# Seven-point convolution in a four-layer network: streams two ahead, late weights at the layer's end, streams of the later two heads rounded by VectorE

## Chip, cores and metric

The kernel runs on the 8 cores of one Trainium2 chip. Each core computes one of the eight images by itself; the cores exchange nothing. The metric is the device time of the slowest core in microseconds. Before the change it is 512.91 us, the median of 3 runs (511.71 to 514.36).

## What is computed

The reference runs four layers on an image of 96 channels and 56x56 pixels. The change lies in the first, the convolutional attention:

```python
qkv = einsum('oc,bchw->bohw', w_qkv, x) + b_qkv          # x is group-normalised; 3 heads of 32 channels
qk = concatenate([q * scale, k], axis=1)                  # 64 channels per head
attn = conv(qk, w_dm, 7x7, padding 3) + b_dm + bias_table # 49 logits per pixel and head
attn = softmax(attn, axis=2)
out = sum(vw * attn[:, :, None], axis=3)                  # 7x7 window of v, weighted
out = einsum('oc,bchw->bohw', w_proj, out) + b_proj       # x = x + out
```

## The kernel before

Layer 0 takes the first 223 us of the profiled execution. For each of 3 heads it does the following.

**Queries.** TensorE projects q and k in four chunks (`queries`, L508), ScalarE copies them to the tile `qk` (`qk_out`); for head 0 VectorE copies two of the four chunks.

**Streams.** The 7x7 convolution is computed along x by interpolation through seven points (HALF_POINT, ONE, MINUS_ONE, TWO, MINUS_TWO, ZERO, INFINITY). For each point VectorE forms a sum of columns of `qk` (`sums`; point ONE also fills the tile `lag`, from which the later points are made), ScalarE rounds it into `stream_high` (`streams`, L649), and VectorE subtracts that from the sum to give `stream_low` (L757). Seven points of three heads are streams 0 to 20. In head 0 the taps are transformed and split in the same way: `short_taps` on ScalarE (L687), the low part on VectorE (L827).

**Convolutions.** `convolve` (L529) issues 24 matmuls per point (12 for INFINITY) of 392 columns, three for each pair of weight and stream tiles. The last four points of head 2 are done in two halves of 196 columns. These are runs 0 to 24. ScalarE or VectorE then folds the result into `logit`: ScalarE for HALF_POINT, ONE and TWO; VectorE for MINUS_ONE and MINUS_TWO (two combinations of L753 and four additions of L859) and for ZERO and INFINITY (one addition, L865).

**Softmax.** TensorE transposes the logits (`turn`, L544), VectorE subtracts the maximum (`shift`, L877 and L878), ScalarE takes the exponential, VectorE sums and divides (`normalise`, L889 to L892), in two halves ("steps") of the image.

**Gather.** SP stores the probabilities to DRAM (L467) and loads them back as a banded matrix into the tile `band` (L480), seven DMAs per step; TensorE multiplies the band by v (`gather`, L570). The band of a step may be loaded only when the matmuls of the other step's gather before it are through. At the end `project` (L583) and an addition on VectorE.

**Late weights.** `late_weights` prepares weights of later layers: some 40 small instructions of VectorE and two square roots of ScalarE. Its inputs, 1154 KB, are loaded at the start into the second half of the tile `band` (`area[1]`). GpSimd clears that half only after the late weights are through (`late_used`); SP waits for both halves to be cleared before it loads the first band. The first half holds the taps until the last of them is rounded.

The order of all this is one list, `layer0_order`. Each engine walks the same list and does its own part of each entry, strictly in order. Stream r + AHEAD stands behind the convolution and the folding of run r, with AHEAD = 4. The PSUM banks are given out in the order of the same list.

Of the kernel before, what the change touches and what calls it, by code (L numbers as in the profile page):

```python
# [31 lines left out]
MC = 7  # L32
# [226 lines left out]
SUM_SLOTS = 11  # L259
AHEAD = 4  # L260
WHOLE = 3
# [3 lines left out]
SCALE = {HALF_POINT: 32 / 45, ONE: -1 / 3, MINUS_ONE: 1 / 9, TWO: 1 / 36, MINUS_TWO: -1 / 60}  # L265
TAP_SCALE = {ZERO: -1 / 2}


# [16 lines left out]
def layer0_order():  # L285


    last = NH - 1
    order = [("queries", 0), ("streams", 0), ("values", 0)] + [("streams", n) for n in range(1, AHEAD)]
    for r, (h, p, q0, n) in enumerate(RUNS):  # L290
        step = (r - FULL_RUNS) // (POINTS - WHOLE) if r >= FULL_RUNS else None
        if p == ONE and h < last:
            order += [("queries", h + 1)]
        order += [("convolve", r)]
        if r == 0:
            order += [("values", 1)]
        if h and p == 0:
            order += [("turn", h - 1, i) for i in range(STEPS)] + [("normalise", h - 1, i) for i in range(STEPS)]
        if h >= 2 and p == ONE:
            order += [("gather", h - 2, 1)]  # L300
        if 0 < h < last and p == ZERO:
            order += [("gather", h - 1, 0)]
        if step == 0 and p == FIRST_GATHER:
            order += [("gather", last - 1, 0)]
        if step == 1 and p == WHOLE:
            order += [("turn", last, 0), ("normalise", last, 0)]
        if step == 1 and p == SECOND_GATHER:
            order += [("gather", last - 1, 1)]
        if r + AHEAD < NH * POINTS:
            order += [("streams", r + AHEAD)]  # L310
        if r == POINTS:
            order += [("late_weights", 0)]
    order += [("turn", last, 1), ("normalise", last, 1)]
    for step in range(STEPS):
        order += [("gather", last, step)] + [("project", NH, step, j) for j in range(2)]
    return order
# [6 lines left out]
def layer0_products():  # L323
    keys = ["gn", "gn_bias"]
    for stage, h, *at in layer0_order():
        if stage == "queries":
            keys += [("qk", h, c) for c in range(4)]
        elif stage == "values":
            keys += [("v", k) for k in VALUES[h]]
        elif stage == "convolve":  # L330
            keys += [("conv", h)]
        elif stage == "project":
            keys += [("proj", i) for i in sevenths(*at)]
        elif stage == "turn":
            keys += [("tr", h, 2 * at[0]), ("tr", h, 2 * at[0] + 1)]
        elif stage == "gather":
            keys += [("av", h, yb, k) for yb in blocks(at[0]) for k in range(2)]
    return keys + ["rest"]


def layer0(nc, s, x_in, consts):
# [4 lines left out]
    with ExitStack() as ctx:  # L346
# [22 lines left out]
        slots += [second[:, :, :].rearrange("p r v -> p (r v)")[:, 0:TAP_COLS]]  # L369
        late, at = area[1], width(LATE)  # L370
        f = parts_of(late, LATE)
        tmp1, tmp2 = late[0:C + 1, at:at + 2 * HF], late[0:C, at + 2 * HF:at + 2 * HF + 3 * C + 4]
        heads = s.xn
# [29 lines left out]
        with nc.Block(no_gpsimd_drain=True) as block:  # L403
            @block.gpsimd
            def _(pool):
# [25 lines left out]
                nc.gpsimd.memset(area[0][0:PR, :], 0.0).then_inc(cleared, 1)  # L431
                pool.wait_ge(late_used, 1)
                nc.gpsimd.memset(area[1][0:PR, :], 0.0).then_inc(cleared, 1)
# [3 lines left out]
            def _(sp):  # L437
# [6 lines left out]
                sp.dma_start(s.small_consts[:, OF_LAYER0:], consts["small"][:, OF_LAYER0:]).then_inc(late_loaded, 16)  # L444
                sp.dma_start(late[:, 0:width(LATE)], consts["late"]).then_inc(late_loaded, 16)


# [10 lines left out]
                for h in range(NH):  # L458
                    for step in range(STEPS):
                        first = image.offset + IMG_FIRST + 2 * step * W * IMG_STEP  # L460
                        sp.wait_ge(prob_ready, STEPS * h + step + 1)
                        if h:
# [20 lines left out]
            def _(pe):  # L483
# [17 lines left out]

                def queries(h):
                    for c in range(4):
                        key = ("qk", h, c)
                        if h or c:
                            take(pe, key)
                        for par in range(2):
                            last = nc.tensor.matmul(  # L508
                                ps(key)[64 * par:64 * par + 64, 0:MC * W], s.k["wqk0"][0:C + 1, 2 * HD * h:2 * HD * (h + 1)],
                                xrows[:, MC * c:MC * (c + 1), 1 - par, :], start=True, stop=True)  # L510
                        last.then_inc(filled(key), 1)

# [74 lines left out]
                for stage, h, *at in layer0_order():  # L587
                    if stage == "queries":
                        queries(h)
# [45 lines left out]
            def _(act):  # L635
# [22 lines left out]

                def qk_out(h):
                    for c in range(4) if h else (0, 2):  # L660
                        full(act, ("qk", h, c))
                        if h and c == 0:

                            act.wait_ge(qk_read, h)
                        for src, dst in placed(h, c):
                            last = copy(dst, src)
                        last.then_inc(emptied(("qk", h, c)), 1)

# [21 lines left out]
                def streams(n):  # L690
                    h, p = divmod(n, POINTS)
                    if h == 0:
                        short_taps(p)
                    act.wait_ge(stream_summed, n + 1)
                    if h:
                        full(act, ("conv", n - POINTS))
                    copy(stream[0][:, p, 1:NT - 1, :], summed_at(p)).then_inc(stream_rounded, 1)

                def phases_out(r):
# [26 lines left out]
                for stage, h, *at in layer0_order():  # L726
                    if stage == "queries":
                        qk_out(h)
                    elif stage == "values":
# [16 lines left out]
            def _(dve):  # L746
# [11 lines left out]

                def queries_out():

                    for c in (1, 3):
                        full(dve, ("qk", 0, c))
                        for src, dst in placed(0, c):
                            last = nc.vector.tensor_copy(dst, src)
                        last.then_inc(emptied(("qk", 0, c)), 1)

# [49 lines left out]
                def streams(n):  # L816
# [7 lines left out]
                    if h == 0:  # L824
                        dve.wait_ge(taps_rounded, p + 1)
                        for k in range(SEGMENTS[p]):
                            last = nc.vector.scalar_tensor_tensor(  # L827
                                out=short(1, p, k), in0=at_point[p][k], scalar=TAP_SCALE.get(p, 1.0),
                                in1=short(0, p, k), op0=ALU.mult, op1=ALU.subtract)
                        last.then_inc(taps_ready, 1)  # L830
                        if p == ONE:
                            two_sums()
                        elif p == MINUS_ONE:
                            minus_two_sums()
                    dve.wait_ge(stream_rounded, n + 1)
                    if h:
                        full(dve, ("conv", n - POINTS))
                    minus(stream[1][:, p, 1:NT - 1, :], summed_at(p), stream[0][:, p, 1:NT - 1, :]).then_inc(
                        streams_ready, 1)
# [58 lines left out]
                for stage, h, *at in layer0_order():  # L898
                    if stage == "queries" and h == 0:
                        queries_out()  # L900
                    elif stage == "streams":
# [5 lines left out]
                    elif stage == "normalise":  # L907
                        normalise(h, *at)
                    elif stage == "late_weights":
                        dve.wait_ge(late_loaded, 32)  # L910
                        late_weights(nc, s, dve, link, f, tmp1, tmp2, tmp8, var_ready, std_ready, late_used)
# [920 lines left out]
def late_layers(nc, s, x_out):  # L1832
# [328 lines left out]
    "fw1_2": (C, FF), "fw2_2": (128, NFT * C), "fw1_3": (C, FF), "fw2_3": (128, NFT * C),  # L2161
}


def width(shapes):
    return sum(cols for _, cols in shapes.values())
# [272 lines left out]
```

## Time and profile before

| | us |
|---|---|
| median of 3 runs | 512.91 |
| the profiled execution's own time | 513.43 |
| span of its slowest core, core 4 | 511.6 |
| PE, DVE, ACT busy in the span | 437.1, 297.5, 188.9 |
| layer 0 ends (layer 1's first instruction on VectorE) | 223.35 |

The profile is of one execution; all starts are counted from the beginning of the span on core 4. PE is TensorE, PEld its weight loads, DVE VectorE, ACT ScalarE, POOL GpSimd, SPq the queue of SyncE that issues DMAs. The duration of a matmul contains its way through the array, so matmuls follow each other more closely than their durations say; starts are to be compared.

### The profile page before, as it was taken

To read this page: it belongs to the slowest core of one execution; us is meant where nothing else is said; L and a number is where in the kernel's file an instruction comes from. 1 tells how busy PE (TensorE), PEld (TensorE's weight loads), DVE (VectorE), ACT (ScalarE), POOL (GpSimd) and SP (SyncE) were. 2 spreads that over 40 slices of the span, in tenths; PEclk is the share of its full clock that TensorE was granted. 3 is DMA by queue.
4 is the path that set the end of the run, shared out by engine and by line. 5 is a ranking of instruction groups with operands and counts; after the bars stand their busy time and mean duration, and the time that the engine had idled before them with its cause. 6 is when DMAs were issued, how large, how long until landed. Compare 5 with 4: busy or idle time off the path is not lost. (4 is left out here: it accounts for less than half of the span.)

```text
span 511.6 us, 7105 instructions; the slowest of 8 cores (501.1 to 511.6 us)
## 1 busy us (share of the span) xinstructions
PE 437.1 (85%) x2645; PEld 328.2 (64%) x2645; DVE 297.5 (58%) x608; ACT 188.9 (37%) x363; POOL 60.3 (12%) x44
## 2 busy tenths in 40 slices
PE   1776996985999778689999899899998998879983
PEld 1364883862876655344887576677668996759551
DVE  3796598888887554074233311944304331997697
ACT  4437414450551211124611011513412231796395
POOL 7410040040000000006220000040000000120021
PEclk9977997997999997899859779999999999999998
DMA  8900000215435464217690061004377742000002
GB/s 220 306 15 0 1 1 0 64 32 151 118 88 158 119 181 120 62 60 204 203 351 35 0 155 34 1 1 185 123 227 155 155 94 70 0 2 1 1 14 81
DMA packets 33289, 48.47 MB, mean 95 GB/s; under 512 B 5512, under 2 KB 29032, under 8 KB 32424
## 3 DMA queue, kind: packets, MB, share of 16 engines
q1 hardware_dynamic: 32232, 46.78, 32.6%
q10 hardware_dynamic: 1024, 1.25, 0.8%
q8 instruction: 21, 0.34, 0.3%
q14 instruction: 12, 0.10, 0.1%
HBM read 30.03 MB, written 17.99 MB: 94 GB/s over the span
## 5 line engine op out<-in xcount | busy, mean ns | idle before, releaser
L162 PE MATMUL psum<-small_consts 128*128 128x320 f32 x186 | 62.2, 483 | 13.3 <-DMA small_consts<-small_in 10.7
L529 PE MATMUL psum<-stream_high,wconv_high 128*98 128x392 f32 (+1 forms) x184 | 62.1, 338 | 6.6 <-DVE stream_low L757 6.6
L529 PE MATMUL psum<-stream_low,wconv_high 128*98 128x392 f32 (+1 forms) x184 | 61.2, 333 | 0.0
L529 PE MATMUL psum<-stream_high,wconv_low 128*98 128x392 f32 (+1 forms) x184 | 61.1, 332 | 0.0
L162 PEld LDWEIGHTS psum<-small_consts 128*128 128x128 f32 x186 | 37.3, 210 | 30.7 <-DMA small_consts<-small_in 10.7
L570 PE MATMUL psum<-band,vt 112*32 112x112 f32 (+6 forms) x312 | 40.4, 645 | 17.9 <-DMA band<-image 17.9
L570 PEld LDWEIGHTS psum<-band,vt 112*32 112x32 f32 x312 | 22.9, 137 | 35.1 <-issue 31.3
L529 PEld LDWEIGHTS psum<-stream_high,wconv_high 128*98 128x98 f32 x184 | 31.4, 171 | 13.2 <-DVE stream_low L757 7.2
L529 PEld LDWEIGHTS psum<-stream_low,wconv_high 128*98 128x98 f32 x184 | 31.5, 171 | 3.1
L529 PEld LDWEIGHTS psum<-stream_high,wconv_low 128*98 128x98 f32 x184 | 31.4, 171 | 3.3
L1887 POOL CAST hq<-act 128x448 fp8e5<-128x448 f16 x14 | 10.1, 723 | 154.0 <-DVE act L2091 123.4
L1757 DVE SCALAR_TENSOR_TENSOR hid<-psum,small_consts 128x384 f32<-128x384 f32 x28 | 15.6, 557 | 19.4 <-PE psum L1637 17.5
L649 ACT ACTIVATE xn<-psum 32x392 f32<-32x392 f32 x24 | 11.8, 490 | 37.5 <-PE psum L570 37.1
L859 DVE TENSOR_TENSOR logit<-logit,pair 98x392 f32<-98x392 f32 (+1 forms) x28 | 23.6, 877 | 0.7
L1721 ACT ACTIVATE rowf<-psum 128x512 f32<-128x512 f32 x21 | 12.5, 597 | 28.2 <-PE psum L1650 28.2
L1667 PE MATMUL psum<-colin,m 128*128 128x192 f32 x112 | 19.8, 329 | 2.5 <-DMA colin<-turn 2.5
L1637 PEld LDWEIGHTS psum<-small_consts,twice 97*128 97x128 f32 x112 | 18.5, 189 | 4.3 <-issue 4.3
L649 ACT ACTIVATE stream_high<-value 128x435 fp32r<-128x435 f32 x9 | 5.1, 567 | 42.8 <-DVE value L799 25.5
L1637 PE MATMUL psum<-small_consts,twice 97*128 97x192 f32 x112 | 19.3, 325 | 1.1 <-PEq L2250 1.1
L1667 PEld LDWEIGHTS psum<-colin,m 128*128 128x128 f32 x112 | 18.1, 190 | 3.2 <-issue 3.1
L1770 DVE TENSOR_SCALAR mirrored<-psum,small_consts 128x384 f32<-128x384 f32 (+1 forms) x14 | 8.4, 603 | 19.7 <-PE psum L1667 19.7
L1731 ACT ACTIVATE images<-psum 96x448 f32<-96x448 f32 (+1 forms) x15 | 7.8, 527 | 32.3 <-PE psum L1681 32.3
(290 smaller groups left out, 861.9 us busy)
## 6 DMA issues: line engine op xcount, KB each, us to landing
band<-image SPq DMA_DIRECT2D x30, 224.0 KB, 4.1
image<-prob SPq DMA_DIRECT2D x12, 392.0 KB, 4.5
turn<-rowf SPq DMA_DIRECT2D x6, 768.0 KB, 3.3
colin<-turn SPq DMA_DIRECT2D x12, 336.0 KB
m<-m_in SPq DMA_DIRECT2D x1, 3584.0 KB, 20.2
band<-image SPq DMA_DIRECT2D x12, 176.0 KB, 3.9
ma<-ma_in SPq DMA_DIRECT2D x1, 1624.0 KB, 23.2
band<-taps_in SPq DMA_DIRECT2D x1, 1372.0 KB, 13.0
```

Source lines behind the costliest of these rows:

```text
L162: nc.tensor.matmul(out[:, 0:WARM_COLS], s.k["ident"][:, :], s.small_consts[:, 0:WARM_COLS], start=True, stop=True)
L529: last = nc.tensor.matmul(ps(key)[0:2 * TAPS, 0:2 * pairs * QV], wconv[w][:, first:first + 2 * TAPS], rows if pairs == QC else rows[:, :, ...
L570: last = nc.tensor.matmul(ps(("av", h, yb, k))[at:at + HD, (lo - y0) * W:(hi + 1 - y0) * W], vt[:, p, HD * h:HD * h + HD], rhs, start=(i = ...
L649: return nc.scalar.activation(out, in_, ACT.Copy)
L859: last = nc.vector.tensor_tensor(out, out, as_logits(pair[0 if o % 2 else 1], r), ALU.add)
L1637: last = nc.tensor.matmul(ps(key)[:, e * HF:(e + 1) * HF], w, k["w1f"][0:C + 1, :], start=True, stop=True)
L1667: last = nc.tensor.matmul(ps(key)[:, e * HF:(e + 1) * HF], k["m2"][:, f * 128:(f + 1) * 128], colin[n % R][:, 2 * i + e, :], start=True, s ...
L1721: nc.scalar.activation(rowf[n % R][:].rearrange("p n h -> p (n h)")[:, 512 * i:512 * (i + 1)], ps(("dft1", n, i)), ACT.Copy).then_inc(empt ...
L1731: nc.scalar.activation(images[n % R][:, i:i + count, :, :].rearrange("p f h x -> p (f h x)"), ps(key)[0:C, 0:count * 2 * RP], ACT.Copy).th ...
L1757: nc.vector.scalar_tensor_tensor(out=hid[n % R][:, 2 * i:2 * i + 2, :], in0=ps(key)[:, 0:2 * HF].rearrange("p (n h) -> p n h", h=HF), scal ...
L1770: folded = nc.vector.tensor_scalar(other, ps(mirror)[:, o:o + count * HF], 0.0, k["sign"][:, :], ALU.max, ALU.mult)
L1887: nc.gpsimd.tensor_copy(hq[n % 2][:, on_pool, :], act1[n % 2][:, on_pool, :], saturate=False).then_inc(hq_pool, 1)
```

## The change

Four edits, all in layer 0.

1. AHEAD goes from 4 to 2. Stream r + 2 stands directly behind the convolution and folding of run r (and behind the turns, where there are some). The two normalisations of a head stand behind the first and the second of the next streams, no longer both in one place.
2. The four chunks of queries of the next head stand one each ahead of the convolutions of ONE, MINUS_ONE, TWO and MINUS_TWO; they stood together ahead of ONE. In head 0 ScalarE's rounding of the taps moves too: those of ZERO, INFINITY and ONE are rounded behind stream 0, the others one stream ahead of their own.
3. Late weights stand at the end of the layer, behind the last normalisation. Their inputs are loaded late, by two DMAs ahead of the store of head 2's first probabilities, into the tiles `lag` and `qk`; GpSimd clears both halves of `band` directly one after the other.
4. In heads 1 and 2 VectorE rounds the stream itself, by a copy.

The diff, cut to its core; its second-to-last part (`def streams`) is ScalarE's, the last is VectorE's:

```diff
-AHEAD = 4
+AHEAD = 2
+ROUNDED = [HALF_POINT, ZERO, INFINITY, ONE, MINUS_ONE, TWO, MINUS_TWO]
...
-    order = [("queries", 0), ("streams", 0), ("values", 0)] + [("streams", n) for n in range(1, AHEAD)]
+    order = [("queries", 0, c) for c in range(4)] + [("streams", 0), ("values", 0), ("streams", 1)]
...
-        if p == ONE and h < last:
-            order += [("queries", h + 1)]
+        if h < last and ONE <= p <= MINUS_TWO:
+            order += [("queries", h + 1, p - ONE)]
...
-            order += [("turn", h - 1, i) for i in range(STEPS)] + [("normalise", h - 1, i) for i in range(STEPS)]
+            order += [("turn", h - 1, i) for i in range(STEPS)]
+        if r + AHEAD < NH * POINTS:
+            order += [("streams", r + AHEAD)]
+        if h and p < STEPS:
+            order += [("normalise", h - 1, p)]
...
-        if r + AHEAD < NH * POINTS:
-            order += [("streams", r + AHEAD)]
-        if r == POINTS:
-            order += [("late_weights", 0)]
-    order += [("turn", last, 1), ("normalise", last, 1)]
+    order += [("turn", last, 1), ("normalise", last, 1), ("late_weights", 0)]
...
-        late, at = area[1], width(LATE)
+        late = [tile[:, :, :, :].rearrange("p r e u -> p (r e u)") for tile in (lag, qk)]
...
                 nc.gpsimd.memset(area[0][0:PR, :], 0.0).then_inc(cleared, 1)
-                pool.wait_ge(late_used, 1)
                 nc.gpsimd.memset(area[1][0:PR, :], 0.0).then_inc(cleared, 1)
...
-                sp.dma_start(late[:, 0:width(LATE)], consts["late"]).then_inc(late_loaded, 16)
...
+                        if (h, step) == (NH - 1, 0):
+                            sp.wait_ge(streams_ready, NH * POINTS)
+                            cut = width(FIRST_LATE)
+                            sp.dma_start(late[0][:, 0:cut], consts["late"][:, 0:cut]).then_inc(late_loaded, 16)
+                            sp.dma_start(late[1][:, 0:rest], consts["late"][:, cut:]).then_inc(late_loaded, 16)
...
                 def streams(n):
                     h, p = divmod(n, POINTS)
-                    if h == 0:
-                        short_taps(p)
+                    if h:
+                        return
+                    if n == 0:
+                        short_taps(HALF_POINT)
                     act.wait_ge(stream_summed, n + 1)
-                    if h:
-                        full(act, ("conv", n - POINTS))
                     copy(stream[0][:, p, 1:NT - 1, :], summed_at(p)).then_inc(stream_rounded, 1)
+                    if n == 0:
+                        for point in (ZERO, INFINITY, ONE):
+                            short_taps(point)
+                    elif n <= TWO:
+                        short_taps(p + 1)
...
-                    dve.wait_ge(stream_rounded, n + 1)
-                    if h:
+                    if h == 0:
+                        dve.wait_ge(stream_rounded, n + 1)
+                    else:
+                        dve.wait_ge(stream_summed, n + 1)
                         full(dve, ("conv", n - POINTS))
+                        link(nc.vector.tensor_copy(stream[0][:, p, 1:NT - 1, :], summed_at(p)))
```

## Rows read from the trace of the kernel before

**Rows 1.** Stretch: length, PE, PEld, DVE, ACT, POOL busy (instructions), granted clock, DMA share, GB/s.

```profile
58.00:121.00 63.00, 50.77 (x264) 41.09 (x266) 53.27 (x102) 20.83 (x30) 12.18 (x2) 0.91 0.17 44
```

**Rows 2.** Timeline of TensorE: start, duration, line; in brackets idle time and its end.

```profile
39.20 2.19 PE L508 MATMUL psum<-x,small_consts 97*64 97x392 f32 x12
45.45 1.57 PE L508 MATMUL psum<-x,small_consts 97*64 97x392 f32 x4 [4.05 <-ACT logit L709]
...
82.75 2.51 PE L544 MATMUL psum<-small_consts,logit 98*112 98x98 f32 x14 [4.28 <-DVE logit L865]
...
120.83 6.95 PE L570 MATMUL psum<-band,vt 112*32 112x280 f32 x52 [6.72 <-DMA band<-image]
...
160.65 6.89 PE L570 MATMUL psum<-band,vt 112*32 112x280 f32 x52 [1.06 <-DMA band<-image]
...
177.08 6.88 PE L570 MATMUL psum<-band,vt 112*32 112x56 f32 x52 [2.93 <-DMA band<-image]
```

**Rows 3.** The same timeline: convolution matmuls after a pause, and 96 without one.

```profile
47.39 0.53 PE L529 MATMUL psum<-stream_low,wconv_high 128*98 128x392 f32 x1
...
50.66 0.53 PE L529 MATMUL psum<-stream_high,wconv_low 128*98 128x392 f32 x1
...
89.70 0.43 PE L529 MATMUL psum<-stream_high,wconv_high 128*98 128x392 f32 x1
...
107.74 0.35 PE L529 MATMUL psum<-stream_high,wconv_low 128*98 128x392 f32 x1
```

**Rows 4.** A stretch of the convolutions' line alone: length, PE, PEld, granted clock, DMA share, GB/s.

```profile
48.00:50.00 2.00, 2.00 (x7) 1.72 (x7) 0.50 0.00 0
```

**Rows 5.** Timeline of VectorE, columns as in rows 2.

```profile
68.19 1.16 DVE L753 SCALAR_TENSOR_TENSOR pair<-psum,pair 98x392 f32<-98x392 f32 x2
...
74.02 2.13 DVE L753 SCALAR_TENSOR_TENSOR lag<-qk 128x1392 f32<-128x1392 f32 x2
...
79.13 0.83 DVE L865 TENSOR_TENSOR logit<-logit,psum 98x392 f32<-98x392 f32 x1
...
82.40 0.61 DVE L757 TENSOR_TENSOR even<-lag 128x435 f32<-128x435 f32 x1
...
84.81 0.61 DVE L757 TENSOR_TENSOR stream_low<-value,stream_high 128x435 fp32r<-128x435 f32 x1 [0.64 <-ACT stream_high L649]
...
90.71 1.46 DVE L889 TENSOR_REDUCE stat<-prob 112x14 f32<-112x686 f32 x1 [0.54 <-ACT prob L724]
...
93.27 1.45 DVE L889 TENSOR_REDUCE stat<-prob 112x14 f32<-112x686 f32 x1
...
97.58 0.26 DVE L2266 TENSOR_SCALAR small_consts<-small_consts 128x192 f32<-128x192 f32 x1
...
109.17 1.16 DVE L753 SCALAR_TENSOR_TENSOR pair<-psum,pair 98x392 f32<-98x392 f32 x2
...
113.57 0.61 DVE L757 TENSOR_TENSOR lag<-lag 128x435 f32<-128x435 f32 x1
```

**Rows 6.** Timelines of GpSimd and VectorE where both work.

```profile
26.52 1.38 POOL L427 TENSOR_TENSOR band<-band 128x392 f32<-128x392 f32 x1
26.95 1.38 DVE L827 SCALAR_TENSOR_TENSOR wconv_low<-band,wconv_high 128x392 fp32r<-128x392 f32 x1
28.25 0.55 DVE L827 SCALAR_TENSOR_TENSOR wconv_low<-second,wconv_high 128x392 fp32r<-128x392 f32 x1
...
64.46 6.09 POOL L431 MEMSET band<- 112x7168 f32 x1 [36.55 <-DVE wconv_low L827]
70.16 0.61 DVE L857 TENSOR_SCALAR pair<-pair 98x392 f32<-98x392 f32 x1
71.57 0.36 DVE L857 TENSOR_SCALAR pair<-pair 98x392 f32<-98x392 f32 x1
...
105.84 6.09 POOL L433 MEMSET band<- 112x7168 f32 x1 [35.29 <-DVE small_consts L2299]
```

**Rows 7.** Timeline of SP's DMA queue: the band loads issued after a gather.

```profile
167.73 4.38 SPq L480 DMA_DIRECT2D band<-image  x7
```

More of the change, by code:

```diff
@@ L326, in layer0_products @@
         if stage == "queries":
-            keys += [("qk", h, c) for c in range(4)]
+            keys += [("qk", h, *at)]
         elif stage == "values":
@@ L369, in layer0 @@
         slots += [second[:, :, :].rearrange("p r v -> p (r v)")[:, 0:TAP_COLS]]
-        late, at = area[1], width(LATE)
-        f = parts_of(late, LATE)
-        tmp1, tmp2 = late[0:C + 1, at:at + 2 * HF], late[0:C, at + 2 * HF:at + 2 * HF + 3 * C + 4]
+        late = [tile[:, :, :, :].rearrange("p r e u -> p (r e u)") for tile in (lag, qk)]
+        rest = width(LAST_LATE)
+        f = {**parts_of(late[0], FIRST_LATE), **parts_of(late[1], LAST_LATE)}
+        tmp1, tmp2 = late[1][0:C + 1, rest:rest + 2 * HF], late[1][0:C, rest + 2 * HF:rest + 2 * HF + 3 * C + 4]
         heads = s.xn
@@ L500, in values, with queries @@
                         last.then_inc(filled(("v", k)), 1)
[L502 to L511, printed above, removed]
+                def queries(h, c):
+                    key = ("qk", h, c)
+                    if h or c:
+                        take(pe, key)
+                    for par in range(2):
+                        last = nc.tensor.matmul(
+                            ps(key)[64 * par:64 * par + 64, 0:MC * W], s.k["wqk0"][0:C + 1, 2 * HD * h:2 * HD * (h + 1)],
+                            xrows[:, MC * c:MC * (c + 1), 1 - par, :], start=True, stop=True)
+                    last.then_inc(filled(key), 1)
                 def convolve(r):
@@ L588, in _ @@
                     if stage == "queries":
-                        queries(h)
+                        queries(h, *at)
                     elif stage == "values":
@@ L657, in values_out, with qk_out @@
                             "p (i c) -> p i c", c=C)).then_inc(emptied(("v", k)), 1)
[L659 to L667, printed above, removed]
+                def qk_out(h, c):
+                    if h == 0 and c % 2:
+                        return
+                    full(act, ("qk", h, c))
+                    if h and c == 0:
+                        act.wait_ge(qk_read, h)
+                    for src, dst in placed(h, c):
+                        last = copy(dst, src)
+                    last.then_inc(emptied(("qk", h, c)), 1)
                 def gather_out(h, step):
@@ L691, in streams @@
                     h, p = divmod(n, POINTS)
-                    if h == 0:
-                        short_taps(p)
+                    if h:
+                        return
+                    if n == 0:
+                        short_taps(HALF_POINT)
                     act.wait_ge(stream_summed, n + 1)
-                    if h:
-                        full(act, ("conv", n - POINTS))
                     copy(stream[0][:, p, 1:NT - 1, :], summed_at(p)).then_inc(stream_rounded, 1)
+                    if n == 0:
[3 more added lines that the diff above has]
+                        short_taps(p + 1)
                 def phases_out(r):
@@ L727, in _ @@
                     if stage == "queries":
-                        qk_out(h)
+                        qk_out(h, *at)
                     elif stage == "values":
@@ L757, in minus, with queries_out @@
                     return nc.vector.tensor_tensor(out, a, b, ALU.subtract)
[L759 to L765, printed above, removed]
+                def queries_out(c):
+                    full(dve, ("qk", 0, c))
+                    for src, dst in placed(0, c):
+                        last = nc.vector.tensor_copy(dst, src)
+                    last.then_inc(emptied(("qk", 0, c)), 1)
                 def half_sums():
@@ L824, in streams @@
                     if h == 0:
-                        dve.wait_ge(taps_rounded, p + 1)
+                        dve.wait_ge(taps_rounded, ROUNDED.index(p) + 1)
                         for k in range(SEGMENTS[p]):
@@ L898, in _ @@
                 for stage, h, *at in layer0_order():
-                    if stage == "queries" and h == 0:
-                        queries_out()
+                    if stage == "queries" and h == 0 and at[0] % 2:
+                        queries_out(*at)
                     elif stage == "streams":
@@ L909, in _ @@
                     elif stage == "late_weights":
-                        dve.wait_ge(late_loaded, 32)
+                        dve.wait_ge(late_loaded, 48)
                         late_weights(nc, s, dve, link, f, tmp1, tmp2, tmp8, var_ready, std_ready, late_used)
@@ L2162 @@
 }
+FIRST_LATE = {n: LATE[n] for n in ("bn1", "bn2_row", "bn2", "fw1_2", "fw2_2")}
+LAST_LATE = {n: LATE[n] for n in ("fw1_3", "fw2_3")}
 def width(shapes):
```

## The prediction

> **What bounds the kernel now.** I read the cores' clocks first, then the stretches of layer 0, then TensorE's timeline for its pauses, then VectorE's, and last GpSimd's and SP's. The change touches nothing behind layer 0, so I carry its shift to the end unchanged.
>
> From 58 to 121 us VectorE is busy 53.3 of 63 us, and nearly all its idle time is round trips to ScalarE: ahead of a low stream it waits 0.64 us for the rounded one [rows 1, 5]. TensorE is busy 50.8 [rows 1]. So VectorE sets the pace in that stretch. TensorE's pauses name their causes: 4.05 us where ScalarE was late in reading a bank, since four chunks of queries stand in front of run 1; 4.28 us for the first transposes; 6.72 us for the first band [rows 2]. The last comes from the late weights: they take VectorE from 97.58 to 105.7, then GpSimd clears its half for 6.09 us, only then is the band issued [rows 5, 6]. From about 141 us on TensorE is the busier one, and from the gather at 160.65 on the layer is a rigid chain: a gather ends, SP issues the other step's band at once (167.73), and the next gather starts at 177.08, 9.5 us behind the end of the first [rows 2, 7]. So the question is how much earlier the gather that ends at 160.65 + 6.89 = 167.5 now ends.
>
> **Prices.** A full point is 24 matmuls; 96 ran from 89.70 to 107.74, so 0.19 each, 4.56 a point, 2.3 for INFINITY or (by columns) for a half point. After the pause of 4.05 us the pitch was (50.66 - 47.39)/10 = 0.327, at a granted clock of 0.50, which is 1.2 GHz [rows 2 to 4]; that held to about 51, some 5.5 us of work, 2.3 us lost. A chunk of queries is 0.6, two turns 2.51/2 = 1.25 at full clock, a gather 6.9 [rows 2]. On VectorE: folding MINUS_TWO 74.02 - 68.19 = 5.8, MINUS_ONE 113.57 - 109.17 = 4.4, ZERO or INFINITY 0.8; streams as they are now: TWO (and HALF_POINT) 84.81 + 0.61 - 82.40 = 3.0, ONE 79.13 - 74.02 = 5.1, the -1 and -2 points 1.8, ZERO and INFINITY 2.4 (counted in operations of 0.61 plus the wait); the shift of both steps from 85.4 to 90.17 is 4.75; one normalisation 93.27 - 90.71 = 2.56; late weights 8.1 up to GpSimd's release [rows 5, 6].
>
> **Part by part.**
>
> *Own rounding.* The copy is not in the trace. Its nearest row from below is the 98x392 TENSOR_SCALAR between SBUF tiles, 0.36; from above, the subtraction of the same 435 columns, 0.61 [rows 5, 6]. It replaces a wait of 0.64. I take 0.37 plus 0.05 for the chain's own wait: 0.2 gained per stream; with 0.61, nothing. ScalarE loses 14 roundings and is not on the path in either version. That VectorE no longer depends on how busy ScalarE is, I count at zero.
>
> But an operation of that fast kind collides with GpSimd. The TENSOR_SCALAR took 0.61 instead of 0.36 when it started at 70.16: GpSimd's clearing ended at 64.46 + 6.09 = 70.55, and 70.55 + 0.2 is its end. A two-input operation shows the same more plainly: it started at 26.95, GpSimd's ended at 27.90, and 27.90 + 0.43 is its end; the next took 0.55 [rows 6]. Now both halves are cleared back to back, 12.2 us from the last rounded tap, in which streams 7 and 8 are rounded. Clearing reads nothing, so I let only the copies wait, not VectorE's two-input operations.
>
> The Trainium skill says it more strongly: "SBUF — State Buffer", "SBUF: two separate sides", calls the pair of ports that VectorE and GpSimd share an exclusive lock, held for the whole instruction by whichever started first. "VectorE: DVE Perf Modes", "Mode 2×_2P", has fp32 copies between SBUF tiles use both ports. By these the copy waits to the clearing's end, as I assume; by the other reading of the row (it ran at single rate, 0.61) it would lose 0.25, and the sum would be that of the second rival.
>
> *Head 0.* The queries' first chunk starts at 39.20 and run 1 behind it at 39.8, not 46.95: 7 us early, no pause, no half clock. Run 2 ends at 49.5, run 3 at 54.7. But stream 4 now stands behind the folding of run 2: 49.5 + 4.4 + 2.2 (with the taps' low part) = 56.1, so TensorE pauses 1.4. Run 4 ends 60.7, run 5 at 65.2; stream 6 stands behind the folding of run 4: 60.7 + 5.8 + 2.4 = 68.9: a pause of 3.7, near the 4.05 after which the clock was halved; run 6 is 12 x 0.327 = 3.9, to 72.8. The clearing runs from 68.3 to 74.4 and on. Stream 7: 68.9 + 0.8 + 1.8 = 71.5, its copy waits to 74.4, ready 75.3. Run 7, partly at the low clock (+2), ends 81.9. Stream 8: 75.3 + 0.8 + 4.0 = 80.1, waits to 80.8, ready 81.8. Run 7 ended at 78.5 before: the 7 us are gone, and 3.4 more.
>
> *Head 1.* VectorE works without a break: shift from 82.5 to 87.3, stream 9 to 88.9, normalisation to 91.5, stream 10 to 94.3, normalisation to 96.8, folding of run 9 to 101.2, stream 11 to 102.8. TensorE: run 10 at 94.3, to 98.9, query chunk to 99.5, pause 3.3, run 11 from 102.8 with the 2.3 of half clock to 109.7, run 12 to 114.2. The band has long been there (the first step's probabilities come at 91.5; the load takes 9.5, and the store, which has no row here, would have to take 13 to matter), so the gather starts at 114.2, not 120.83: here the 8.1 us of late weights and GpSimd's 6.1 behind them show, 6.6 early in all.
>
> *Head 2.* Gather to 121.1, run 13 to 123.4; stream 15 stands behind its folding: 123.4 + 0.8 + 4.9 = 129.1. Run 15 to 133.7, gather to 140.5, run 16 to 145.1, run 17 to 147.4. Stream 18 behind the folding of run 16: 145.1 + 4.4 + 1.6 = 151.1: pause 3.7, half clock (+2.3), run 18 to 155.7, run 19 to 158.1, gather to 165.0. Before, streams 16 to 20 were ready by then and no such pause stood here. 167.5 - 165.0 = 2.5 early. Hand-overs between engines, left out above at four places on this path, cost about 0.25 each: 1.0. That leaves 1.5.
>
> *The end.* Late loads go out behind the band of head 2's other step, at about 172 in the old count, which is in flight to 177.08, and ahead of the store of head 2's first probabilities; 1154 KB. I charge 0.5 for what they delay; up to 3 if they hold up the band or the store, since the chain has no slack. Late weights (8.1 us) lie behind the last normalisation beside the gather and the band's load (VectorE idle), ScalarE's two roots ahead of its first read of the gather; the additions of the projection come some 2 us late, while TensorE waits for the last band anyway. Zero. If that cover were gone, 2.
>
> **Sum.** 1.5 - 0.5 = 1.0 gained; I add 0.5 for the first place, where the wait for ScalarE's busy stretches falls away. 1.5 us. The profiled execution took 513.43 around a span of 511.6, so 511.9; it lies 0.5 above the median, on which scale it is 512.91 - 1.5 = 511.4.
>
> **Rivals.**
>
> *A, the forecast*, 511.4, own range 508.5 to 514.
>
> *B, the copies don't wait for GpSimd* (or at single rate only): streams 7 and 8 are ready at 72.6 and 78.8, 3 us less: 508.4. For: only one row shows a wait for a clearing. Against: its end fits to 0.02, and the two-input row fits a wait too [rows 6].
>
> *C, GpSimd keeps the port* (slower than before). The second clearing has nothing to wait for; if it gets the port before the copy that waits, stream 7 comes at 81.4, stream 8 at 87.2, 5.4 later: 516.8. It decides as soon as one copy waits over 4 us longer than I assume. For: back-to-back instructions of GpSimd have no gap. Against: at 27.90 VectorE got in within the tenth in which GpSimd ended [rows 6], though nothing of GpSimd's stood behind.
>
> *D, the late loads cost the tail its 3 us*: 513.9. For: no slack between gather, band and gather. Against: the chain's transfers are short beside its gathers, and TensorE is at work for 6.9 us of it.
>
> *E, the clock isn't halved* at pauses of 3.3 to 3.7: two times 2.3 less: 506.8. For: all three are shorter than the only pause whose aftermath has a row, 4.05. Against: by little.
>
> *F, the edits do not act*: AHEAD could have no effect, were the streams early anyway. Excluded: each stream stands behind a folding on an in-order engine; it is inside A.
>
> **How the numbers follow.** Chances: A 0.40, B 0.22, C 0.15, D 0.13, E 0.10. A measurement of this kernel tells about 0.5%, 2.6 us, from no change. Faster than 510.3: A 0.10, B 0.19, E 0.09: 0.38. Within: A 0.26, B 0.03, C 0.02, D 0.08, E 0.01: 0.40. Slower: 0.22. The range of 506.0 to 516.5 leaves out half of C and the low end of E and B. Cases of both signs hold chances, so A's own range stands with it.
>
> **What would show it.** Run 1 starts at about 40. Pauses of 3 to 4 us stand ahead of runs 6, 11 and 18, each for a low stream, with the clock at 0.5 behind them. The copies of streams 7 and 8 take seconds of their own only while GpSimd clears: over 2 us and under 1; if both show 0.4 to 0.6, B holds. The first gather starts at about 114, the one at 160.65 now ends at 165 to 166. The forecast is wrong if the pauses ahead of runs 6, 11 and 18 are absent, or if the gather's end and the span's differ in their shift by over 1.5 us.

## The result: slower by 1.0%

The changed kernel takes 516.91 us, the median of 6 runs (516.32 to 519.38); the kernel before took 512.36 beside it. The ratio is 1.0099, with a 95% interval of 1.0071 to 1.0127: about 5 us slower, where 1.5 us faster was forecast. The measured time is that of rival C (516.8), just outside the range. All ratios, here and below, leave out executions in the chip's slower state; the medians keep them.

The profiled execution spans 517.1 us on its slowest core, again core 4; before it was 511.6. These are VectorE's and GpSimd's timelines there, at the point where the plan and the trace part (start, duration, line; in brackets the idle time before and what ended it):

```profile
70.13 0.56 DVE L835 SCALAR_TENSOR_TENSOR wconv_low<-band,wconv_high 128x392 fp32r<-128x392 f32 x1
...
73.32 0.61 DVE L762 SCALAR_TENSOR_TENSOR value<-even,value 128x435 f32<-128x435 f32 x1
73.97 9.17 DVE L848 CAST stream_high<-value 128x435 fp32r<-128x435 f32 x1
83.17 0.61 DVE L766 TENSOR_TENSOR stream_low<-value,stream_high 128x435 fp32r<-128x435 f32 x1
...
88.46 0.39 DVE L848 CAST stream_high<-value 128x435 fp32r<-128x435 f32 x1
...
112.09 0.61 DVE L848 CAST stream_high<-lag 128x435 fp32r<-128x435 f32 x1
...
70.81 6.08 POOL L433 MEMSET band<- 112x7168 f32 x1 [42.36 <-DVE wconv_low L835]
76.83 6.07 POOL L434 MEMSET band<- 112x7168 f32 x1
```

The new copy, the rounding of stream 7, takes 9.17 us. The same instruction takes 0.39 at 88.46. It starts 3.16 us into GpSimd's first clearing and ends at 83.14, which is 0.24 behind the end of the second (76.83 + 6.07 = 82.90). The second clearing starts without a gap; on this core VectorE does not get in between.

On others it does. The same execution on core 0 (GpSimd, then VectorE):

```profile
68.34 6.07 POOL L433 MEMSET band<- 112x7168 f32 x1 [41.56 <-DVE wconv_low L835]
74.35 6.33 POOL L434 MEMSET band<- 112x7168 f32 x1
...
71.49 3.16 DVE L848 CAST stream_high<-value 128x435 fp32r<-128x435 f32 x1
```

Here the copy ends at 74.65, 0.24 behind the first clearing, and the second clearing takes 0.26 longer. Cores 0, 2 and 7 show 3.14 to 3.16 us for this copy, cores 1, 3, 4, 5 and 6 show 9.15 to 9.17. On all eight it starts 3.15 to 3.18 us into the first clearing, so its start doesn't tell the two groups apart; what does is not shown. Counted from the start of run 0 on its own core, the third gather (the one that began at 160.65 before) ends at 135.8 to 136.4 us on the three cores and at 141.0 to 141.9 on the five. The time is that of the slowest core, so it is enough that some cores lose: core 4 is one of the five.

TensorE's timeline of core 4 shows what that costs:

```profile
71.51 0.64 PE L532 MATMUL psum<-stream_high,wconv_high 128*98 128x392 f32 x1 [3.71 <-DVE stream_low L766]
...
83.84 0.64 PE L532 MATMUL psum<-stream_high,wconv_high 128*98 128x392 f32 x1 [8.10 <-DVE stream_low L766]
84.28 0.53 PE L532 MATMUL psum<-stream_low,wconv_high 128*98 128x392 f32 x1
84.61 0.53 PE L532 MATMUL psum<-stream_high,wconv_low 128*98 128x392 f32 x1
```

Run 7 is held 8.10 us for the low stream, and then goes at the slow pitch of 0.33 that [rows 3] showed after a pause. The first gather starts at 121.6, not at 114.2 as forecast (before: 120.83, [rows 2]); the gather that began at 160.65 now begins at 165.5, and ends 4.8 us later than before; 1.1 of this lie ahead of run 0, which starts later on this core (30.45 against 29.38), though not on the median core (29.24 against 29.34). From there the rigid chain carries 4.8 to 5.5 us to the end of the layer.

### The profile page after: what moved, and what is told of

It is laid out like the page before. It is cut to its first block and busy times, and to the rows that moved or that the text cites. A ratio compares the mean times of both kernels' runs of the same rounds, so it can differ in the third digit from the quotient of the medians.

```text
span 517.1 us, 7089 instructions; the slowest of 8 cores (499.9 to 517.1 us)
## 1 busy us (share of the span) xinstructions
PE 441.4 (85%) x2645; PEld 329.6 (64%) x2645; DVE 311.6 (60%) x622; ACT 178.4 (35%) x347; POOL 59.5 (12%) x44
## 5 line engine op out<-in xcount | busy, mean ns | idle before, releaser
L532 PE MATMUL psum<-stream_high,wconv_high 128*98 128x392 f32 (+1 forms) x184 | 64.8, 352 | 23.5 <-DVE stream_low L766 23.5
L532 PE MATMUL psum<-stream_low,wconv_high 128*98 128x392 f32 (+1 forms) x184 | 63.3, 344 | 0.0
L532 PE MATMUL psum<-stream_high,wconv_low 128*98 128x392 f32 (+1 forms) x184 | 63.0, 343 | 0.0
L532 PEld LDWEIGHTS psum<-stream_high,wconv_high 128*98 128x98 f32 x184 | 33.0, 179 | 34.0 <-DVE stream_low L766 26.9
L573 PE MATMUL psum<-band,vt 112*32 112x280 f32 (+6 forms) x312 | 40.8, 648 | 10.4 <-DMA band<-image 10.4
L532 PEld LDWEIGHTS psum<-stream_high,wconv_low 128*98 128x98 f32 x184 | 33.1, 180 | 3.5
L532 PEld LDWEIGHTS psum<-stream_low,wconv_high 128*98 128x98 f32 x184 | 33.1, 180 | 3.1
L870 DVE TENSOR_TENSOR logit<-logit,pair 98x392 f32<-98x392 f32 (+1 forms) x28 | 21.8, 811 | 0.7
L1016 POOL MEMSET val<- 1x3136 f32 x1 | 2.7, 2706 | 156.4 <-DVE pooled L1308 156.4
L718 ACT ACTIVATE logit<-psum,small_consts 98x392 f32<-98x392 f32 x12 | 9.4, 947 | 29.7 <-PE psum L547 27.7
```

The costliest lines, as they stand in the source:

```text
L532: last = nc.tensor.matmul(ps(key)[0:2 * TAPS, 0:2 * pairs * QV], wconv[w][:, first:first + 2 * TAPS], rows if pairs == QC else rows[:, :, ...
L573: last = nc.tensor.matmul(ps(("av", h, yb, k))[at:at + HD, (lo - y0) * W:(hi + 1 - y0) * W], vt[:, p, HD * h:HD * h + HD], rhs, start=(i = ...
L718: last = nc.scalar.activation(phase(r, o), as_logits(ps(key), r), ACT.Identity, bias=s.k["bias0"][:, h:h + 1], scale=SCALE[p] / 2 ** o)
L870: last = nc.vector.tensor_tensor(out, out, as_logits(pair[0 if o % 2 else 1], r), ALU.add)
```

## The experiments

I held two theories. **Port theory:** an instruction of VectorE of the fast kind (a copy, cast or scaling between dense SBUF tiles, such as those of 0.36 to 0.39 us) that meets a clearing waits for the end of all clearings queued. By cores 0, 2 and 7 the word "all" is too strong: it can get in between, but need not. **Lookahead theory:** the loss comes from streams that stand behind a folding of two runs back, with TensorE pausing ahead of runs 6, 11 and 18. The kernels were timed in groups, each beside its own runs of the kernel before, so the ratios are to be compared; 1% is 5.1 us. Single instructions are those of the slowest core of the profiled execution, where no other core is named.

| kernel | median us | ratio to before | 95% interval |
|---|---|---|---|
| changed kernel | 516.9 | 1.0099 | 1.0071 to 1.0127 |
| e1_clear_early | 514.4 | 1.0056 | 1.0029 to 1.0083 |
| e2_act_7_8 | 506.5 | 0.9911 | 0.9877 to 0.9945 |
| e3_act_all | 510.6 | 0.9984 | 0.9951 to 1.0017 |
| e4_late_only | 515.9 | 1.0099 | 1.0063 to 1.0135 |
| e5_mid_clear | 512.3 | 1.0015 | 0.9987 to 1.0044 |
| e6_mid_act_7 | 508.0 | 0.9934 | 0.9896 to 0.9971 |
| e7_ahead3 | 501.7 | 0.9796 | 0.9752 to 0.9839 |
| e8_own_only | 514.5 | 1.0051 | 1.0022 to 1.0081 |
| e9_late_no_port | 512.0 | 1.0007 | 0.9976 to 1.0037 |
| e10_ahead3_back_to_back | 506.4 | 0.9898 | 0.9842 to 0.9954 |
| e11_ahead4 | 503.2 | 0.9806 | 0.9737 to 0.9875 |
| e12_late_early | 510.6 | 0.9984 | 0.9956 to 1.0012 |
| e13_gap | 511.0 | 0.9967 | 0.9937 to 0.9997 |

### No copy meets a clearing: e2_act_7_8

```diff
 def streams(n):          # ScalarE
-    if h:
+    if n >= 9:
         return
...                        # VectorE
-    if h == 0:
+    if n < 9:
         dve.wait_ge(stream_rounded, n + 1)
```

> The changed kernel, with streams 7 and 8 rounded by ScalarE and the other twelve by VectorE; both clearings stay back to back. Port theory: no copy meets a clearing, stream 7 is ready some 8.5 us earlier, the time falls by 7 to 8.5 us, to about 509, under the kernel before. The two clearings keep their 6.1 us each. Lookahead theory: 515 to 517.

Measured 506.5, ratio 0.9911: 1.9% under the changed kernel, 9.6 us by the ratios. The two clearings are as long and as close as before (69.75 and 75.77, 6.1 each), but ScalarE rounds, and run 7 follows run 6 without a pause. This is the port theory's sign and slightly more than its size. Counted from run 0, the third gather ends 9.8 us earlier (131.3 against 141.1, medians of the eight cores), so the gain is all made in layer 0. The pauses ahead of runs 6, 11 and 18 all stand, with 3.72, 2.54 and 3.89 us, so the kernel is faster than before in spite of them.

### The gap alone: e13_gap

```diff
 nc.gpsimd.memset(area[0][0:PR, :], 0.0).then_inc(cleared, 1)
+pool.wait_ge(streams_ready, POINTS + 1)
 nc.gpsimd.memset(area[1][0:PR, :], 0.0).then_inc(cleared, 1)
```

> The changed kernel, with one wait added on GpSimd: the second clearing starts only once stream 7 is ready. Both clearings and all of VectorE's work are as in the changed kernel. If the copy of stream 7 lost its 6 us because the second clearing already stood behind the first, it now waits only to the end of the first, 3.2 us instead of 9.2, although nothing is cleared early; the copy of stream 8 comes some 5 us into the second clearing and waits 1 us or less. Time 4 to 6 us under the changed kernel: 511 to 513. If instead VectorE never gets the ports between two clearings for another reason (its copy needs GpSimd idle for longer), the copy waits on and the second clearing with it: 516 or more.

Measured 511.0, ratio 0.9967: 1.3% (6.8 us) under the changed kernel, by one added wait; a little more than expected. GpSimd's timeline and the copies in VectorE's:

```profile
69.87 6.08 POOL L433 MEMSET band<- 112x7168 f32 x1 [42.45 <-DVE wconv_low L836]
76.89 6.08 POOL L435 MEMSET band<- 112x7168 f32 x1 [0.94 <-DVE stream_low L767]
...
73.02 3.17 DVE L849 CAST stream_high<-value 128x435 fp32r<-128x435 f32 x1
81.52 1.70 DVE L849 CAST stream_high<-value 128x435 fp32r<-128x435 f32 x1
89.11 0.39 DVE L849 CAST stream_high<-odd 128x435 fp32r<-128x435 f32 x1
```

The copy of stream 7 now takes 3.17 and ends at 76.19, again 0.24 behind the end of a clearing (75.95); that of stream 8 takes 1.70 and ends 0.25 behind the end of the second (82.97). The other seven cores show the same (3.15 to 3.18, and 1.70 to 1.73). So with nothing directly behind a clearing, VectorE's copy gets in at its end on every core; with a second clearing directly behind, it got in on three of eight. That was the step left open, and it is the one at which the prediction failed.

### Clearing one half earlier: e1_clear_early and e5_mid_clear

```diff
 last.then_inc(cleared, 1)                    # e1: behind the pads, at 10 us
+nc.gpsimd.memset(area[1][0:PR, :], 0.0).then_inc(cleared, 1)
...
 pool.wait_ge(ones_summed, 3)                 # e5: behind the sums of taps, at 28 us
+nc.gpsimd.memset(area[1][0:PR, :], 0.0).then_inc(cleared, 1)
...
-nc.gpsimd.memset(area[1][0:PR, :], 0.0).then_inc(cleared, 1)
```

> The changed kernel, with the second half of the band cleared at the start of the layer, where GpSimd is idle, so that only one clearing (6.1 us) stands behind the last rounded tap. Port theory (VectorE's own rounding of stream 7 waited 9.17 us because GpSimd's second clearing got the shared port ahead of it): the copy of stream 7 waits only to the end of the one clearing, about 3 us instead of 9.2, the pause ahead of run 7 falls from 8.1 to about 2.5, and the time falls by about 5.5 us, to about 511. Lookahead theory (the loss comes from streams standing behind the folding two runs back, pauses ahead of runs 6, 11 and 18): the copy gets faster but the time stays within 1.5 us of 516.9, since the pause only moves on.

Measured 514.4, ratio 1.0056: 0.4% (2.2 us) better than the changed kernel, where I expected 5.5. The copy did fall to 3.17 us and the pause ahead of run 7 to 2.09. But I had put a new collision at the start. VectorE and GpSimd there:

```profile
11.51 4.69 DVE L2272 TENSOR_SCALAR small_consts<-small_consts 128x32 f32<-128x32 f32 x3
13.00 3.21 DVE L197 COPY small<-psum 96x2 f32<-96x2 f32 x1
...
10.05 6.07 POOL L419 MEMSET band<- 112x7168 f32 x1
```

Three scalings of 32 columns, 0.34 us together in the other kernels, take 4.69 and end with the row at 16.20, behind the clearing (16.12). The group norm's copy stands behind them, so layer 0 starts some 3 us late (run 0 at 32.04), which is about what is missing.

> The changed kernel, with the second half of the band cleared behind GpSimd's last sum of taps (about 28 us), where VectorE issues only instructions with two tensor inputs for 30 us. Port theory: nothing collides there, and only one clearing is left for the copy of stream 7 to wait for: 3.2 us instead of 9.2. Unlike the run that cleared it at 10 us, the start is not delayed by the 3 us that VectorE's scaling of weights waited there. So 6 us under the changed kernel: about 510.5 to 511. Rival (the early clearing's small gain meant that the wait of stream 7 is mostly covered by other pauses): 513 to 514.

At 28 us nothing collides: ratio 1.0015, 4.3 us under the changed kernel, between the two figures expected. The copy takes 3.09, as foreseen, and in layer 0 this kernel and e13_gap are alike: the third gather ends 135.5 and 136.2 us behind run 0's start (medians of the cores), against 141.1 in the changed kernel. With stream 7 given to ScalarE besides:

> As the last, and stream 7 alone rounded by ScalarE. No copy meets a clearing, and ScalarE's single round trip costs 0.2. Port theory: as with streams 7 and 8 on ScalarE, 505.5 to 507. Lookahead theory for what is left: pauses of 3.7, 2.5 and 3.9 us ahead of runs 6, 11 and 18 still stand.

Measured 508.0, ratio 0.9934: not to be told from e2_act_7_8, and 1 us above what I expected.

### All streams on ScalarE: e3_act_all

Edit 4 undone, the rest kept.

> The changed kernel with the rounding of all streams given back to ScalarE (edit 4 undone, the rest kept). Port theory: like the run with streams 7 and 8 alone, plus 12 round trips of about 0.2 us of which half lie on the path: about 1 us slower than that, 509 to 511. If own rounding is of no worth in itself, the two are equal. Lookahead theory: 515 to 517.

Measured 510.6, ratio 0.9984, within the expectation. But it lies 0.7% behind e2_act_7_8, where I gave the other twelve own roundings 1 us. The traces confirm the 0.7%, which is 3.7 us: counted from run 0, the third gather ends at 135.0, not 131.3 (medians of the cores). ScalarE is busy when stream 9 is to be rounded, and VectorE waits 1.48 to 1.85 us for it on every core, where its own copy takes 0.39; the pause ahead of run 11 grows from 2.54 to 3.19. So own rounding is worth well over the 1 us that I gave it. How much each of the other roundings adds was not separated.

### Each edit alone on the kernel before: e4_late_only, e9_late_no_port, e8_own_only

e4_late_only is edit 3 in the kernel before.

> The kernel before with edit 3 alone: late weights at the layer's end, their inputs loaded late into two other tiles, both clearings back to back; streams four ahead and rounded by ScalarE. If 8.1 us of late weights and 6.1 of the clearing behind them are what held the first gather: that gather starts 6 to 8 us earlier (113 to 115) and, as streams four ahead leave no pause in head 2, 6 to 8 us reach the end: 505 to 507. Rival (TensorE and the chain of gathers bind from there on): under 3 us, 510 or more. The late loads between two gathers cost at most 0.7 us of it, as in the changed kernel, where the pair of gathers lay 10.2 us apart instead of 9.5.

Measured 515.9, ratio 1.0099: as slow as the whole change, without its copies and with streams four ahead. I had expected 505 to 507. The first gather starts at 120.93 (before: 120.83), behind a pause of 11.04 us ahead of the first transposes. VectorE's timeline:

```profile
70.13 6.59 DVE L859 TENSOR_SCALAR pair<-pair 98x392 f32<-98x392 f32 x1
...
77.53 0.35 DVE L859 TENSOR_SCALAR pair<-pair 98x392 f32<-98x392 f32 x1
...
110.84 0.61 DVE L759 TENSOR_TENSOR stream_low<-lag,stream_high 128x435 fp32r<-128x435 f32 x1 [6.09 <-ACT stream_high L651]
```

The first row is the instruction of [rows 6] that took 0.61 in the kernel before. There the clearing ended at 70.55 and nothing followed. Here a second one follows, and it takes 6.59 (6.58 to 6.62 on all eight cores). The kernel before owed its 0.25 us to the wait for the late weights, which kept the clearings 41 us apart. The last row names the second loss: ScalarE, with four chunks of queries in one block, rounds stream 12 six us late. Before, VectorE did late weights meanwhile and then waited 1.69 us there.

e9_late_no_port takes the collision out of it (one half cleared at 28 us, the other behind the folding of run 4):

> The kernel before with edit 3 alone, as in the run of that edit, but with one half of the band cleared at 28 us and the other only once run 4 is folded. Port theory: in the run of edit 3 alone one scaling in the folding of run 4 took 6.6 us, held by the two clearings; without it the time falls by 5 to 6 us, to about 510, 1 to 2 under the kernel before. Rival (what held it was ScalarE, whose rounding of stream 12 came 6.1 us late): unchanged, 515 to 516.

Measured 512.0, ratio 1.0007: 0.9% less than e4_late_only, as the port theory has it; and no faster than before, where I expected 1 to 2 us. ScalarE's late rounding stayed (6.09 us again), but that doesn't account for it: counted from run 0, the third gather ends at 133.7, in the kernel before at 138.0 (medians of the cores), and the time doesn't show it. That stays open. Edit 3 by itself, then, brought nothing that could be measured.

> The kernel before with edit 4 alone: VectorE rounds the streams of heads 1 and 2, the rest is as it was, the two clearings 41 us apart. Port theory: the copy of stream 7 (a dense tile, the fast kind, 0.39 us) meets the first clearing and waits to its end, some 3 us; the copy of stream 12 (from the tile lag, 0.61 us wherever it was seen, so at single rate) meets the second and takes 0.61 all the same. Against that stand 12 shorter round trips and ScalarE's late roundings: 510 to 513. If the copy from lag waits too, up to 5 us more, 515.

Measured 514.5, ratio 1.0051: slower than before, and above the 510 to 513 that I expected; beyond the held copy I didn't look for the reason. Both signs of the theory stand in one trace (VectorE, then GpSimd):

```profile
66.10 3.72 DVE L839 CAST stream_high<-value 128x435 fp32r<-128x435 f32 x1
...
108.40 0.61 DVE L839 CAST stream_high<-lag 128x435 fp32r<-128x435 f32 x1
...
63.50 6.08 POOL L431 MEMSET band<- 112x7168 f32 x1 [36.80 <-DVE wconv_low L826]
107.25 6.10 POOL L433 MEMSET band<- 112x7168 f32 x1 [37.67 <-DVE small_consts L2301]
```

The copy from the dense tile `value` waits to the clearing's end. The copy from the strided tile `lag`, of the same 435 columns, runs inside a clearing in its usual 0.61. Only the fast kind collides with a clearing.

### Distance of the streams: e7_ahead3, e11_ahead4, e10_ahead3_back_to_back

e7_ahead3 is e6_mid_act_7 with

```diff
-AHEAD = 2
+AHEAD = 3
...
 pool.wait_ge(taps_ready, POINTS)
+pool.wait_ge(combined, 2)
 nc.gpsimd.memset(area[0][0:PR, :], 0.0).then_inc(cleared, 1)
```

> As the last, with streams three ahead instead of two, and the first half of the band cleared only once run 4 is folded, so that the folding's three scalings don't meet it. Lookahead theory: stream r + 3 no longer waits for the folding of run r + 1; the pauses ahead of runs 6, 11 and 18 fall under 1 us each, the half clock behind them goes, and 5 to 8 us are gained: 499 to 502. Rival (VectorE is full between runs 7 and 12, so a stream issued earlier only delays a folding or a normalisation): the pauses ahead of runs 6 and 18 shrink, the one ahead of 11 doesn't, 503 to 505.

Measured 501.7, ratio 0.9796: 2.0% faster than the kernel before and 3.0% than the changed one. TensorE pauses only 2.00 us ahead of run 7 and 2.47 ahead of run 18; the pauses ahead of runs 6 and 11 are gone. The stretches, columns as in [rows 1]:

```profile
58.00:121.00 63.00, 60.57 (x339) 46.93 (x338) 58.98 (x94) 20.18 (x29) 6.08 (x1) 0.97 0.29 74
```

Before, TensorE was busy 50.77 of these 63 us at a granted clock of 0.91 [rows 1]; now 60.57 at 0.97. Both engines are full, VectorE with 59.0. So the lookahead theory holds beside the port theory: two ahead costs about 1.4% (0.9934 against 0.9796), though the pause ahead of run 18 did not fall under 1 us as expected.

> The changed kernel with streams four ahead, one half of the band cleared at 28 us, the other once stream 10 is ready (about 80 us), where 5 us of shifting with two-input instructions follow. VectorE rounds all streams of heads 1 and 2. If distance is what is left: the pause of 2.5 us ahead of run 18 goes, 498 to 501. Rival (three ahead is enough, a fourth only puts sums ahead of the foldings): the same as three ahead, 500 to 503, or slower by 1.

Measured 503.2, ratio 0.9806, the same as three ahead. Its pause ahead of run 18 is gone, but one of 5.12 us stands ahead of the first transposes: my reading, not tested, is that with stream 7 ahead of the fourth chunk's run and sums ahead of foldings, `logit` is ready later. One copy (86.38, 1.19 us) still met the end of a clearing. A fourth brings nothing here.

> The changed kernel with streams three ahead and nothing else: both clearings back to back, directly behind the last rounded tap. Port theory: stream 6 now stands ahead of the folding of run 4, so the clearings start ahead of its scalings, and one of these (0.36 us free) takes 6 to 11 us; the kernel loses 8 to 10 us against the one with the same distance and no collision: 509 to 511. Lookahead theory alone: 502 to 504, like that one.

Measured 506.4, ratio 0.9898. One scaling of run 4's folding takes 8.19 us (63.78 to 71.97, with the clearings ending at 71.76) and TensorE pauses 9.60; but against e7_ahead3 the kernel loses 5.2 us, not the 8 to 10 I expected (to the third gather it is 7.5, medians of the cores). The pause of 2.0 us ahead of run 7 in that kernel may be absorbed in it. Again not every core loses: on cores 2, 3 and 4 this scaling takes 2.20 us and the next one, which meets the second clearing, 5.41 or 5.42; on the other five it takes 8.19 to 8.23.

### Late weights where they were: e12_late_early

> The kernel with streams three ahead and no collision (501.7), with edit 3 undone: late weights behind run 7 again, their inputs in the second half of the band, which is cleared only after them. Late-weights theory: VectorE has no slack between runs 7 and 12, so 8.1 us come back, and the band waits for the clearing behind them: 508 to 510. Rival (edits 2 and 4 bring the gain, late weights hid behind TensorE): under 3 us, 502 to 505.

Measured 510.6, ratio 0.9984: 9.6 us above e7_ahead3 by the ratios. Here edit 3 seems worth most. It is not a pure measurement: of the 9.6 a part is a new collision, since the clearing behind the late weights (96.26) held the copy of stream 11 for 5.81 us. How much of the 9.6 is late weights proper wasn't separated.

## Why the prediction was wrong, step by step

**Own rounding and GpSimd: the step that failed.** The mechanism was read rightly from [rows 6], and its rule held wherever it was met: the held copies and the scalings of 392 columns that I read ended 0.2 to 0.25 us behind a clearing (83.14 behind 82.90, 76.72 behind 76.51, 71.97 behind 71.76), the scalings of 32 columns 0.08 behind. The failing sentence is "its copy waits to 74.4, ready 75.3". It took for certain that VectorE gets in between two clearings that are queued back to back. In the profiled execution it did so on three cores, and there the copy took 3.14 to 3.16 us, as forecast; on the other five the second clearing went first and the copy took 9.15 to 9.17. On core 4 stream 7 was ready at 83.8. With a gap between the clearings (e13_gap) no core lost. On the five cores this is rival C, to which I gave 0.15: stream 7 at 81.4 and 516.8 in all, against 83.8 and 516.9. That the total fits to 0.1 is luck, as other steps were off by 1 to 2 us each. The plan also summed up one core, where the time is the slowest of eight: a hand-over that is lost on some cores counts as lost. The evidence "against" that I weighed highest was a VectorE instruction that got in at 27.90; nothing of GpSimd's stood behind that one, as I noted, so it was no evidence on this. The Trainium skill ("SBUF — State Buffer", "SBUF: two separate sides") has the pair of ports locked for a whole instruction by whichever starts first; the trace agrees for one instruction against one (e13_gap, 76.19 behind 75.95). With two clearings in a row, a copy that had been waiting for 3 us lost the pair to the second clearing on five cores and got it on three.

**The copy's price.** Taken as 0.37; on core 4 it is 0.39 for eight of the ten copies from `value` and `odd` (the others are stream 7 and one of 0.64), and 0.61 to 0.63 for the four from `lag`, which don't collide. What the copy replaces was priced too low: the round trip at 0.2 a stream, ScalarE's busy stretches at zero; twelve roundings given back to ScalarE cost 3.7 us (e3_act_all against e2_act_7_8).

**Head 0.** Run 1 was to start at 39.8 and did at 41.5: the layer's start came 1.1 us later in this execution, and a chunk of queries between convolutions takes 0.81 from start to start, not 0.6. The pause ahead of run 6 was to be 3.7 with half clock behind it: 3.71, pitch 0.33. The pause ahead of run 4 was to be 1.4 and is 0.33.

**Head 1.** Once stream 7 is there, the plan holds with a shift: pause ahead of run 11 2.28 (3.3 forecast), behind it a granted clock of 0.50 from 112 to 114 and 0.83 from 114 to 116, shorter than the 5.5 us assumed, first gather at 121.6 (114.2), 7.4 us late for 8.5 lost on stream 7. Late weights and the second clearing did leave the way of the first band, as foreseen: it was never waited for.

**Head 2.** Pause of 3.89 ahead of run 18 (3.7 forecast). The granted clock fell for a shorter time than assumed: 0.89 already from 162 to 164.

**The end.** From the gather's end to the next gather's start 10.2 us, against 9.5: charged at 0.5 for the late loads; that these 0.7 are theirs was not separated. VectorE's late weights (200.5 to 208.7) lay beside the last band; the additions came late and nothing waited.

So one term of the sum was too small, by the 6 us between the 9.17 that the copy took and the 3.17 that it takes when only one clearing holds it; that the rest, some of it too high and some too low, nearly cancelled is luck.

## What to carry to other kernels

Before an instruction moves to VectorE, look at what GpSimd does at that time. A copy or scaling between dense SBUF tiles (the kind that runs in 0.39 instead of 0.61 us) waits for a clearing to end, and can lose its place to one queued behind without a gap (on five cores of eight, on five of eight and on all eight, in the three kernels where one met such a pair); where the slowest core counts, take it as lost. A wait on the clearing engine, seemingly a cost, may be what keeps them apart. Put long clearings where VectorE issues only two-input instructions, and give a stream enough distance that no folding of an engine in strict order stands between it and its user; here distance, free ports and late weights together gave 2.0%, where free ports with two ahead gave 0.7 to 0.9% and edit 3 by itself none that could be measured.

## What the runs showed of the hardware

Two-input instructions of VectorE ran through the clearings at their usual 0.61 us, and so did a copy of strided columns; dense copies, casts and scalings did not. The small scalings of 32 columns waited for a clearing's end as one of 392 did (4.69 us for three of them, 6.59 for the one), so how long VectorE is held goes by GpSimd's instruction, not by its own size. When a clearing ended with another queued directly behind it, VectorE's waiting instruction went next on some cores and the second clearing on others, in one and the same execution (3.16 us against 9.17); with 0.94 us between the clearings it went next on all eight. And a copy of 435 columns held by two clearings ended 0.24 us behind them, less than its free 0.39; why wasn't looked into.
